# Projections of the later batches at every second cycle, no unread products beside them, and another order of transfers

**Profiler page.** How to read it: one execution, slowest core, us unless ns; L and a number is a source line. 1 busy time by engine, 2 the same in 40 slices (tenths; PEclk the granted TensorE clock), 3 DMA queues, 4 the chain that set the end, 5 groups by cost and what they waited for, 6 DMA issues and landing times.

```text
span 1127.5 us, 19400 instructions
## 1 busy us (share of the span) xinstructions
PE 1047.8 (93%) x6342; PEld 511.5 (45%) x6342; DVE 836.1 (74%) x1564; ACT 805.8 (71%) x1485; POOL 650.5 (58%) x817
## 2 busy tenths in 40 slices
PE   4588889989999999999999999999999999999797
PEld 3133333434454445444544445444544454445575
DVE  6877688877788778877788778877787778812654
ACT  2068777678777787777777777777777777776675
POOL 3814475336666666656566666666665666664322
PEclk9579899999999999999999999999999999999899
DMA  4516566534332444444443434244434443243464
GB/s 124 160 44 208 190 209 209 164 95 135 122 114 84 135 125 136 124 127 125 123 118 108 145 112 120 90 139 125 136 109 131 125 127 103 95 122 124 133 205 131
DMA packets 91258, 147.93 MB, mean 131 GB/s; under 512 B 14372, under 2 KB 32600, under 8 KB 91160
## 3 DMA queue, kind: packets, MB, share of 16 engines
q1 hardware_dynamic: 91160, 146.70, 43.0%
HBM read 114.54 MB, written 31.59 MB: 130 GB/s over the span
## 4 chain that ended last, share of the span: by engine, by line
PE 79%; DVE 9%; ACT 5%; DMA 3%; issue 2%; SPq 1%; POOL 1%; POOLq 0%; DVEq 0%; ACTq 0%
PE ps L521 18%; PE ps L506 18%; PE ps L485 13%; PE ps L487 10%; PE ps L486 10%; DVE mxp L839 5%; ACT probs L718 3%; PE ps L511 1%; PE ps L611 1%; DVE weighted L991 1%; PE ps L560 1%; PE ps L651 1%; PE ps L707 1%; DMA o_dram<-oT 1%; PE ps L646 1%
## 5 line engine op out<-in xcount | busy, mean ns | idle before, releaser
L839 DVE TENSOR_REDUCE mxp<-ps 128x1 f32<-128x512 f32 x1024 | 655.7, 684 | 170.5 <-PE ps L506 158.8
L718 ACT ACTIVATE probs<-ps 128x512 f32<-128x512 f32 x1024 | 556.2, 595 | 233.1 <-PE ps L511 232.3
L506 PE MATMUL ps<-K,Q 24*128 24x512 f32 x1024 | 265.1, 512 | 56.7 <-DVE mxp L839 30.0
L1123 POOL TENSOR_TENSOR mid_lo<-mid,mid_hi 128x512 fp32r<-128x512 f32 x209 | 267.1, 1278 | 16.7
L521 PE MATMUL ps<-probs,V 128*32 128x512 f32 x2048 | 275.3, 609 | 0.2 <-ACT probs L718 0.2
L506 PEld LDWEIGHTS ps<-K,Q 24*128 24x128 f32 x1024 | 100.3, 187 | 364.3 <-DVE mxp L839 310.9
L511 PE MATMUL ps<-Q,K 32*128 32x512 f32 x1024 | 259.1, 499 | 0.0
L1122 POOL CAST mid_hi<-mid 128x512 fp32r<-128x512 f32 x209 | 127.7, 611 | 210.1 <-ACT mid L718 210.1
L718 ACT ACTIVATE mid<-ps,b1T 128x512 f32<-128x512 f32 x256 | 176.7, 690 | 0.1
L485 PE MATMUL ps<-t_hi,w_hi 128*128 128x512 f32 x256 | 124.7, 487 | 0.0
L1131 POOL TENSOR_TENSOR accT<-accT,weighted 128x512 f32<-128x512 f32 x64 | 86.6, 1353 | 62.1 <-DVE weighted L991 62.1
(11 more groups left out here) (185 smaller groups left out, 864.4 us busy)
## 6 DMA issues: line engine op xcount, KB each, us to landing
w_hi<-w_dram SPq DMA_DIRECT2D x128, 256.0 KB, 3.0
w_lo<-w_dram SPq DMA_DIRECT2D x128, 256.0 KB, 4.0
route_bc<-route_dram SPq DMA_DIRECT2D x64, 256.0 KB, 4.4
K<-k_dram SPq DMA_DIRECT2D x128, 96.0 KB
o_dram<-oT SPq DMA_DIRECT2D x32, 256.0 KB, 2.0
Q<-q_dram SPq DMA_DIRECT2D x128, 48.0 KB
w_raw<-in_L_ffn_W SPq DMA_DIRECT2D x16, 256.0 KB, 4.4
w_dram<-w_hi SPq DMA_DIRECT2D x8, 512.0 KB, 2.7
```

Source lines behind the costliest of these rows:

```text
L506: mm(a_bank(("max", c, k, i)), Q[wm % BUFS][s, P * nt:P * (nt + 1)], K[wm % BUFS][s, HALF * mh:HALF * (mh + 1)], start=True, stop=True).th ...
L718: return act_fn(dst, b_bank(key)[part, cols] if src is None else src(b_bank(key)), func, **kw).then_inc(sig("b_drained"), 1)
L839: red(mxp[:, wm % 2, i // 2, i % 2, 2 * k + j:2 * k + j + 1], a_bank(("max", c, k, j)), X, ALU.max).then_inc(sig("a_drained"), 1)
L1123: tt(mid_lo[:, s, :], mid[:, f % 2, :], mid_hi[:, s, :].bitcast(F32), ALU.subtract).then_inc(sig("mid_split"), 1)
```

**Starting point.**

- Time, median of 3: 1132.0 us (1130.62 to 1132.15)
- The profiled execution: time, span: 1129.36 us, 1127.5 us
- PE busy: 1047.8 us (93%)
- DVE busy: 836.1 us (74%)
- ACT busy: 805.8 us (71%)
- POOL busy: 650.5 us (58%)
- PE's share of the chain that ended last: 79%

**Reference program.**

```python
# x is (4, 1024, 128) f32, 16 heads of 8; modulation sa, ca, ga, sb, cb, gb comes from c
h = layernorm(x) * (1 + ca) + sa
qkv = (h @ Wqkv).reshape(4, 1024, 3, 16, 8).transpose(2, 0, 3, 1, 4)
q, k, v = qkv[0], qkv[1], qkv[2]
attn = softmax(einsum('bhnd,bhmd->bhnm', q, k) * (SCALE / 0.72) * alpha + beta) * gamma
ka = small_network(concat(q.mean(-2), k.mean(-2)))      # one factor for each batch, head and channel
out = einsum('bhnm,bhmd->bhnd', attn, v * (1 + ka))
x = x + ga * (merge_heads(out) @ Wproj + bproj)
h = layernorm(x) * (1 + cb) + sb
t = h @ W_in + b_in
route = top_2_of_8(softmax(t @ W_gate + b_gate))        # weights of the two experts kept
mid = relu(einsum('nd,edh->neh', t, W1) + b1)           # 8 experts, 512 wide
moe = einsum('ne,ned->nd', route, einsum('neh,ehd->ned', mid, W2) + b2)
x = x + gb * (moe @ W_out + b_out)
```

**Change tried.** The 18 projection pieces stand at cycles 5, 7, 9, ... 39 in place of 5, 6, 8, 10, 11, 13 and the same ten and twenty cycles later. Their size is the same: `PART_OF_N` is 512. The unread product is left out in cycles 5 to 39 and stays in 0 to 4 and 40 to 46. In the transfer queue the rows of maxima are now the first thing of their cycle; a unit's loads of q and k come two cycles later, behind them; the stores of projections come one cycle later after their piece; loads and stores of the experts' weights for splitting stand at cycles listed by hand; the load of `xg` comes two cycles later.

```diff
--- before.py
+++ after.py
@@ -58,19 +58,28 @@
 TURN_AT = -3
 
 
+PARTS_OF_N = 2
+PART_OF_N = N // PARTS_OF_N
+SPREAD = 3 * PARTS_OF_N
+
+
 def qk_cycle(b, i):
-    return TURN_AT + 2 * B + 10 * (b - 1) + 5 * i // 3
+
+    return 5 + 2 * SPREAD * (b - 1) + 2 * i
 
 
 EXTRA = defaultdict(list)
 for b in range(1, B):
     for f in range(2):
         EXTRA[TURN_AT + 2 * (b - 1) + f].append(("turn", b, f))
-    for i in range(6):
-        EXTRA[qk_cycle(b, i)].append(("qk", b, i // 2, i % 2) if i < 4 else ("v", b, i - 4))
+    for i in range(SPREAD):
+        r, f = i // PARTS_OF_N, i % PARTS_OF_N
+        EXTRA[qk_cycle(b, i)].append(("qk", b, r, f) if r < 2 else ("v", b, f))
+
 
 for c in range(FIRST_UP):
-    EXTRA[c].append(("warm",))
+    if not qk_cycle(1, 0) <= c <= qk_cycle(B - 1, SPREAD - 1):
+        EXTRA[c].append(("warm",))
 for w in range(UNITS):
     EXTRA[w * PER - 3].append(("mturn", w))
 KA = dict(b1=3, kmean=4, kturn=7, kax=9, kphi=9, kpsi=11, kphi2=11, kpsit=18, kout=20)
@@ -310,8 +319,9 @@
         AHEAD = 16
 
 
-        def split_cycle(e):
-            return 1 + 5 * e
+
+        SPLIT_AT = (0, 6, 10, 15, 18, 23, 26, 31)
+        PARTS_AT = (6, 10, 14, 18, 22, 26, 30, 34)
 
         block = ctx.enter_context(nc.Block())
 
@@ -391,14 +401,16 @@
                 sp.dma_start(dst, src).then_inc(sig("loaded"), 16)
 
             for c in range(-LEAD, LAST):
-                if (c + LEAD + 8) % PER == 0:
-                    w = (c + LEAD + 8) // PER
+                if c % PER == PER - 2 and 0 <= (c + 2) // PER < UNITS:
+                    max_rows((c + 2) // PER)
+                if (c + LEAD + 6) % PER == 0:
+                    w = (c + LEAD + 6) // PER
                     if 3 <= w < UNITS:
                         load_group(w)
                 for b in range(1, B):
                     for r in range(2):
-                        if c == qk_cycle(b, 2 * r + 1) + 2:
-                            sp.wait_ge(sig("qk_split"), 4 * (b - 1) + 2 * r + 2)
+                        if c == qk_cycle(b, PARTS_OF_N * r + PARTS_OF_N - 1) + 3:
+                            sp.wait_ge(sig("qk_split"), 2 * PARTS_OF_N * (b - 1) + PARTS_OF_N * (r + 1))
                             store_qk(b, r)
                 if c == KA["kmean"] + 1:
                     sp.wait_ge(sig("b_drained"), B_AT["kmean",] + 1)
@@ -412,18 +424,16 @@
                     sp.wait_ge(sig("fac_stored"), 16)
                     for b in range(B):
                         sp.dma_start(vfac[:, b:b + 1], fac_dram[b * H:(b + 1) * H, :].rearrange("h (d o) -> (h d) o", o=1)).then_inc(sig("fac_loaded"), 16)
-                if c % PER == PER - 2 and 0 <= (c + 2) // PER < UNITS:
-                    max_rows((c + 2) // PER)
                 if c == -2:
                     for dst, src in loads[AHEAD:]:
                         sp.dma_start(dst, src).then_inc(sig("loaded"), 16)
                 for e in range(E):
-                    if c == split_cycle(e):
+                    if c == SPLIT_AT[e]:
                         if e >= 2:
                             sp.wait_ge(sig("w_split"), e - 1)
                         sp.dma_start(w_raw[:, e % 2, 0:DM], a["L0_ffn_W1"][e]).then_inc(sig(f"raw_loaded{e % 2}"), 16)
                         sp.dma_start(w_raw[:, e % 2, DM:].rearrange("p (c d) -> p c d", d=C), a["L0_ffn_W2"][e].rearrange("(c p) d -> p c d", p=P)).then_inc(sig(f"raw_loaded{e % 2}"), 16)
-                    if c == split_cycle(e) + 4:
+                    if c == PARTS_AT[e]:
                         sp.wait_ge(sig("w_split"), e + 1)
                         for i, src in enumerate((w_hi, w_lo)):
                             sp.dma_start(w_dram[e, i], src[:, e % 2, :].bitcast(F32)).then_inc(sig(f"w_stored{e % 2}"), 16)
@@ -433,7 +443,7 @@
                     sp.dma_start(o_dram[w].rearrange("j r n -> (j r) n"), oT[:, w % 2, :]).then_inc(sig(f"o_stored{w % 2}"), 16)
                 for h in range(HALVES):
                     r = c - half_start(h)
-                    if r == -12:
+                    if r == -10:
                         if h:
                             sp.wait_ge(sig("a_drained"), A_AT["p_proj", h - 1] + 1)
                         sp.dma_start(xg[:, :, :], a["L0_attn_x"][h // 2][HALF * (h % 2):HALF * (h % 2 + 1)].rearrange("(t p) c -> p t c", p=P)).then_inc(sig("xg_loaded"), 16)
@@ -557,11 +567,11 @@
                 fill_b(key)
                 if piece[0] == "qk":
                     r, f = piece[2:]
-                    m = mm(b_bank(key), wqkv[:, C * r:C * (r + 1)], hT[:, b, HALF * f:HALF * (f + 1)], start=True, stop=True)
+                    m = mm(b_bank(key)[:, 0:PART_OF_N], wqkv[:, C * r:C * (r + 1)], hT[:, b, PART_OF_N * f:PART_OF_N * (f + 1)], start=True, stop=True)
                 else:
                     f = piece[2]
-                    for t in range(HT):
-                        m = mm(b_bank(key)[:, P * t:P * (t + 1)], hT[:, b, HALF * f + P * t:HALF * f + P * (t + 1)], wqkv[:, 2 * C:3 * C], start=True, stop=True)
+                    for t in range(PART_OF_N // P):
+                        m = mm(b_bank(key)[:, P * t:P * (t + 1)], hT[:, b, PART_OF_N * f + P * t:PART_OF_N * f + P * (t + 1)], wqkv[:, 2 * C:3 * C], start=True, stop=True)
                 m.then_inc(sig("b_filled"), 1)
 
             def ka(piece):
@@ -794,12 +804,13 @@
                               accum_out=hsum[:, b * 2 + f:b * 2 + f + 1])
                     elif piece[0] == "qk":
                         b, r, f = piece[1:]
-                        need(act, "qk_split", 4 * (b - 2) + 2 * r + f + 1)
-                        drain(piece, qk_raw[:, r, HALF * f:HALF * (f + 1)], ACT.Identity, scale=qk_scale[:, r:r + 1])
+                        need(act, "qk_split", 2 * PARTS_OF_N * (b - 2) + PARTS_OF_N * r + f + 1)
+                        drain(piece, qk_raw[:, r, PART_OF_N * f:PART_OF_N * (f + 1)], ACT.Identity, cols=slice(0, PART_OF_N), scale=qk_scale[:, r:r + 1])
                     elif piece[0] == "v":
                         b, f = piece[1:]
-                        drain(piece, v_heads[:, b, 4 * f:4 * f + 4, :, 0:HD], ACT.Copy,
-                              src=lambda at: at.rearrange("p (t h d) -> p t h d", h=H, d=HD))
+                        tq = PART_OF_N // P
+                        drain(piece, v_heads[:, b, tq * f:tq * (f + 1), :, 0:HD], ACT.Copy,
+                              src=lambda at: at[:, 0:PART_OF_N].rearrange("p (t h d) -> p t h d", h=H, d=HD))
                     elif piece[0] == "up":
                         f = piece[1]
                         e = f // CH % E
@@ -1131,7 +1142,7 @@
                 tt(accT[:, h % 2, :], accT[:, h % 2, :], weighted[:, n % 2, :], ALU.add).then_inc(sig("moe_added"), 1)
 
             def split_qk(b, r, f):
-                cols = slice(HALF * f, HALF * (f + 1))
+                cols = slice(PART_OF_N * f, PART_OF_N * (f + 1))
                 pool.wait_ge(sig("b_drained"), B_AT["qk", b, r, f] + 1)
                 pool.wait_ge(sig(f"qk_stored{r}"), 48 * b)
                 ch.link(copy(qk_hi[:, r, cols], qk_raw[:, r, cols]))
@@ -1201,7 +1212,7 @@
                     if piece[0] == "qk":
                         split_qk(*piece[1:])
                 for e in range(E):
-                    if c == split_cycle(e) + 2:
+                    if c == SPLIT_AT[e] + 2:
                         split_expert(e)
                 if c == KA["kpsi"] + 3:
                     pool.wait_ge(sig("ka_var"), 1)
```

**After the run.** Slower: a run takes 1.0% more time than it did.

The changed kernel takes 1141.99 us, median of 7 executions (1138.81 to 1151.29), against 1131.86 us before (1129.76 to 1133.92). The ratio is 1.010, with a 95% interval of 1.007 to 1.013: the change makes the kernel slower by 1%. The profiled execution took 1141.99 us, with a span of 1140.2 us against 1127.5 us.

The account below looks back on a forecast made before the run. VectorE's maxima were taken to bound early cycles, PE those with a projection, early changes carrying to the end. Gains of 7 and 1.5 us, less 2 and 0.5 us, gave 6 us less: 1126 us, range 1118 to 1136 us.

Parts of the forecast that it names:

- one more fall of the clock costs 2 us: Early cycles: fewer products leave PE idler, so the granted clock can fall once more; 2 us allowed.
- the strongest way to the other side: Clock stays low over ten or more early cycles, each over 1 us longer; about 1140 us; slower given 0.18.
- 18 projections times 0.38 us, 7 us less: Cycles with a projection: PE is the limit, so the unread product's 0.43 us less about 0.05 us comes off each.
- cycles with nothing extra: Early cycles without a projection: VectorE's maxima are the floor, 2.84 us a cycle; removing the unread product gives nothing.
- the rows of maxima ahead in the queue, 1.5 us less: Transfer queue: maxima ahead of stores should remove PE's 2.16 us wait at 156.61 us; counted as 1.5 us.
- sharing of cycles, 0.5 us more: Transposes of the rows of maxima and the second stage's first products share cycles with projections; costs 0.5 us.
- spreading the projections changes little: Cycles 5 to 39: spreading changes little by itself, since the projections' number and size stay; no separate term.

**Why the prediction was wrong.**

The kernel was forecast at 1126 us, 6 us less than before, and took 1142 us, 10 us more; it lay outside the range of 1118 to 1136 us.

**The main cause is TensorE's granted clock.** In the profiled executions, the stage of the change has 41.0 us at 1.2 GHz after and 10.2 us before. A cycle here is one round of scores, exponentials and products with the values. The cycles from 2 to 65 that hold low clock in either trace are 9.3 us longer after, of 12.7 us between the spans; a spell from 103.4 to 130.7 us alone makes cycles 11 to 17 8.5 us longer (35.58 us for 27.04 us). With only the unread products left out, projections and transfers untouched, the kernel took 1140.4 us for 1131.1 us, its cycles at full clock 3.6 us less in sum and those touched by a low clock 12.9 us more. Over 67 executions of the kernel before and seven others, the time follows the time at low clock with a correlation of 0.91, 0.29 us for each us. It does so within one kernel as well: over 25 executions of the kernel before with 0.90, and within all kernels together with 0.34 us for each us. By this slope the 36 us that the changed kernel's executions have more at low clock on average make an estimated 12 us, for a mean loss of 11 us. The changed kernel's executions of 1138.8 us and 1151.3 us had mean clocks of 0.957 and 0.937.

**Step: one more fall of the clock costs 2 us.** This is the term that failed; it measured 9.3 us in the stage of the change. The mechanism was named (fewer products leave PE idler, and the clock can fall behind a wait for ScalarE), but it was sized by one short fall, 6.8 us long, that the profile before happened to show. The same wait of 2.0 us behind the table loads of cycle 10, harmless before, stood ahead of 27.3 us of low clock after. The case given as the strongest way to the other side, a clock that stays low over ten or so cycles and gives about 1140 us, is close to what happened, though in four spells that touch 13 cycles and not in one; it had too small a chance. In the changed kernel the four spells of the stage began behind waits of PE of 2.02, 2.47, 2.30 and 3.47 us, for ScalarE twice, VectorE and GpSimd. Why a wait starts a spell in one kernel or execution and not in another is not shown.

The Trainium skill, page "TensorE: Matmul & The Clock Gate", section "HAM oscillation — how this bites in real kernels" (HAM is its name for the monitor that sets the clock), describes falls behind long waits for data; the falls here stood behind the waits just given. The section "A second HAM failure mode: psum-queue depth-cycling" of the same page says of another kernel, which cycles through banks of PSUM, the memory that products are written to, that short idle moments between groups of matmuls made the clock go up and down. Waits of that kind are here too, about 0.8 us for VectorE between the quads, but the kernel before has them at full clock as well, so no run here shows that they brought it down.

**Step: 18 projections times 0.38 us, 7 us less.** The direction was right, the size not. With the products alone left out, the cycles at full clock were 3.6 us less in sum, but 2.0 us of that is a wait for rows of maxima that fell away because PE came later; 1.6 us are left, in cycles that hold 13 of the 18 projections. At full clock a cycle with a q or k piece and no unread product takes 3.23 us for 3.38 us, 0.15 us less. The forecast took PE for the limit of such a cycle, since VectorE had been idle. But the weight load behind the unread product, at 104.66 us of the kernel before, still waited 0.33 us for a reduction of VectorE, and with the product left out that wait grew to 1.04 us: most of the product's 0.43 us had run while PE would otherwise wait. In cycles with nothing extra nothing was gained, as forecast; they take 2.7 to 2.8 us in the trace, a little under the 2.84 us of the forecast.

**Step: the rows of maxima ahead in the queue, 1.5 us less.** The size held where it could be seen alone: with the transfers moved and nothing else, cycle 23 took 3.61 us for 5.59 us and cycle 21 0.6 us more, 1.4 us less together. In the changed kernel the gain is not this step's at that place: with the transfers as before in the changed kernel, cycle 23 took 3.60 us too, and the wait, 2.2 us, stood at cycle 39.

**Step: sharing of cycles, 0.5 us more; and what the sum did not have.** Cycles 36 to 39, in which the second stage's first products share with the last two projections, took 14.46 us for 13.84 us, 0.6 us more, as forecast. The sum had no term for GpSimd, and the same move of transfers and weight splits made new waits there. PE waited 3.47 us at cycle 29 for row maxima behind expert weights in GpSimd's queue, and the clock was low behind it; cycles 29 to 31 took 15.0 us for 10.0 us. With the transfers moved alone the kernel took 1141.5 us for 1131.1 us, with all unread products in place; about half of that is estimated to be the clock and half the waits themselves. So each of the two parts is enough for a loss of 7 to 10 us by itself (ratios of 1.0078 and 1.0065), and the parts do not add: together they cost 10 us. With the transfers put back in the changed kernel it took 1147.5 us, with the unread products put back 1139.5 us, with half of them back, in the cycles without a projection, 1139.0 us; no repair alone recovered the kernel before.

**Step: spreading the projections changes little.** At full clock this held: with projections and unread products changed and the transfers as before, the full-clock cycles were 2.7 us less in sum than before, about 0.7 us without cycle 23. Whether every second cycle is worse for the clock stays open. With the unread products out and the old transfers, spreading alone went with 1147.5 us for 1140.4 us, of 4 and 5 executions that overlap; with the products in and the new transfers it took 1139.5 us for 1141.5 us.

The changed kernel's two low spells at 363 and 486 us are 2 us of the difference between the profiled spans. They stand behind a wait for VectorE that the kernel before has too, at full clock. The changed kernel, then the kernel before:

```profile
361.67 0.50 PE L516 MATMUL ps<-K,Q 24*128 24x512 f32 x1 [1.78 <-DVE mxp L850]
...
352.20 0.50 PE L506 MATMUL ps<-K,Q 24*128 24x512 f32 x1 [1.78 <-DVE mxp L839]
```

Spells came in the same cycles (78 and 109) in three other kernels. Whether the transfers' new order, which goes on in these cycles, has a part in them was not tested.

**What to carry to other kernels.**

Work that nobody reads can be worth more than it costs: before it is taken out, look at the granted clock stretch by stretch and count the waits that the kernel survives at full clock, since each of them may become the start of a long slow spell. When a wait is gone in an experiment, look whether the edit removed it or only moved the moment at which the engine arrives. When transfers or side work on an engine off the critical path are moved, follow that engine's whole queue up to the next small result that TensorE waits for. And where the clock is close to falling, compare several executions with their clocks; a single profile shows one draw.

**What the runs showed of the hardware.**

- The clock stayed at 0.50 for 27.3 us while PE was busy for most of the time: 5.1 to 5.4 us of each 6 us from 108 to 126 us in the changed kernel. The kernel before was busy 5.0 to 5.3 us of each 6 us from 102 to 114 us, at 1.00. The busy time in the profile does not tell at which clock an engine ran.
- At 1.2 GHz the probabilities' product of a cycle took 1.94 us for 1.07 us, but a whole cycle only 4.2 us for 2.8 us (cycle 14): two reductions of VectorE took 1.29 us at either clock, and at full clock PE waits for them in such a cycle.
- A low spell of 3.4 us made its cycle among the experts' products 1.0 to 1.1 us longer (cycles 78 and 110 of the changed kernel), and the spell of 27.3 us made its cycles 8.5 us longer: both are about 0.3 us for each us at low clock.
- Waits behind the same table loads were followed by spells of different length. At the first pair (cycle 10) it was none in the kernel before, 27.3 us in the changed kernel and 6.8 us with only the unread products left out; at the second pair (cycle 16) it was 6.8, 3.4 and 20.5 us. The Trainium skill, page "TensorE: Matmul & The Clock Gate", section "What's actually happening", says that the monitor runs on its own time and is not reset by a kernel's start, which would make executions of one kernel differ; the spread from 1138.8 to 1151.3 us agrees, and no run here shows the monitor itself.
